# First attention's values split over two steps, second attention's queries scaled ahead of the last sums, shared tiles in pairs

**Trace summary.** How to read it: one execution, slowest core, us unless ns; L and a number is a source line. 1 busy time by engine, 2 the same in 40 slices (tenths; PEclk the granted TensorE clock), 3 DMA queues, 4 the chain that set the end, 5 groups by cost and what they waited for, 6 DMA issues and landing times.

```text
span 1213.8 us, 16300 instructions
## 1 busy us (share of the span) xinstructions
PE 953.3 (79%) x5499; PEld 794.4 (65%) x5499; DVE 721.6 (59%) x1685; ACT 430.7 (35%) x809; POOL 279.5 (23%) x225
## 2 busy tenths in 40 slices
PE   5998998989986630576767755777868999999998
PEld 3876867867865520465656632544547989999898
DVE  7267667577478989222222468988986445444343
ACT  4546455454563410111111104355354232332322
POOL 0323303304300000588888720101100000000000
PEclk9999998999989765777787857887869999999899
DMA  8004000000000141578887655000000000000000
GB/s 293 4 1 150 2 1 1 1 1 1 1 1 1 44 123 41 121 167 181 177 184 165 115 132 204 1 3 1 1 1 1 1 18 2 1 17 0 18 1 18
DMA packets 58945, 66.48 MB, mean 55 GB/s; under 512 B 5069, under 2 KB 55687, under 8 KB 58119
## 3 DMA queue, kind: packets, MB, share of 16 engines
q1 hardware_dynamic: 45236, 46.45, 12.4%
q0 software_dynamic: 12288, 18.88, 8.8%
q10 hardware_dynamic: 1363, 0.37, 0.1%
HBM read 48.13 MB, written 17.56 MB: 54 GB/s over the span
## 4 chain that ended last, share of the span: by engine, by line
PE 49%; DVE 19%; issue 13%; DMA 6%; ACT 6%; POOL 6%; ACTq 0%; DVEq 0%; POOLq 0%
PE bank L2039 12%; PE bank L2065 7%; PE bank L1737 4%; DMA acc<-y,dst_now 4%; PE bank L1692 4%; PE bank L1722 3%; PE bank L1926 3%; POOL acc L507 2%; PE bank L2050 2%; DMA xg<-table,src_now 2%; POOL q_lo L486 2%; POOL xg L497 2%; DVE cand L919 2%; PE bank L1713 2%; DVE keyT L922 2%
## 5 line engine op out<-in xcount | busy, mean ns | idle before, releaser
L2039 PE MATMUL bank<-gu_hi,xnT_split 128*128 128x352 f32 x640 | 164.0, 330 | 4.9 <-DVE soft L1235 3.7
L486 POOL TENSOR_TENSOR q_lo<-soft,q_hi 128x512 fp32r<-128x512 f32 x64 | 93.2, 1456 | 237.5 <-ACT soft L1373 237.3
L2039 PEld LDWEIGHTS bank<-gu_hi,xnT_split 128*128 128x128 f32 x640 | 114.7, 192 | 5.6 <-DVE soft L1235 4.0
L507 POOL DMA_INDIRECT acc<-y,dst_now x64 | 102.6, 1603 | 26.8 <-issue 18.3
L2039 PE MATMUL bank<-gu_lo,xnT_split 128*128 128x352 f32 x320 | 104.6, 327 | 0.0
L1235 DVE SCALAR_TENSOR_TENSOR soft<-sg,combine_w,bank 128x176 f32<-128x176 f32 x160 | 56.4, 395 | 70.1 <-PE bank L2039 64.2
L726 DVE COPY qT<-bank 128x512 f32<-128x512 f32 x64 | 44.2, 691 | 88.5 <-PE bank L1737 87.4
L497 POOL DMA_INDIRECT xg<-table,src_now x64 | 64.1, 1002 | 116.8 <-DVE src_now L952 97.6
L972 DVE TENSOR_SCALAR y<-bank,xg 128x256 f32<-128x256 f32 x64 | 28.0, 480 | 103.7 <-PE bank L1854 103.7
L1581 ACT ACTIVATE sg<-bank 128x352 f32<-128x352 f32 x80 | 37.0, 464 | 127.4 <-PE bank L2039 123.3
L1841 PEld LDWEIGHTS bank<-xgT,w_gu 128*88 128x88 f32 x512 | 76.1, 194 | 6.8 <-issue 4.3
(11 more groups left out here) (270 smaller groups left out, 2224.0 us busy)
## 6 DMA issues: line engine op xcount, KB each, us to landing
w_gu<-in_L_ffn_w_gu SPq DMA_DIRECT2D x32, 352.0 KB
w_dn<-in_L_ffn_w_down SPq DMA_DIRECT2D x32, 176.0 KB
acc<-zeros SPq DMA_DIRECT2D x2, 2176.0 KB
acc_rows<-acc SPq DMA_DIRECT2D x8, 512.0 KB, 5.0
gu<-in_L_gu SPq DMA_DIRECT2D x1, 3520.0 KB, 14.7
table<-xw SPq DMA_DIRECT2D x4, 640.0 KB, 3.4
wo<-in_L_xattn_Wo SPq DMA_DIRECT2D x2, 1024.0 KB, 15.5
wq<-in_L_xattn_Wq SPq DMA_DIRECT2D x1, 2048.0 KB, 17.8
```

The lines of the kernel that those rows point to most:

```text
L486: pool.tensor_tensor(q2_lo[:, h % 3, :], q2[h % 2], q2_hi[:, h % 3, :], ALU.subtract).then_inc(q2_split, 1)
L507: pool.indirect_dma_start(acc[e], bass.IndirectOffsetOnAxis(ap=dst_now[:, q, e:e + 1], axis=0), y[:, q, e, :], None, compute_op=ALU.add).t ...
L2039: mm = pe.matmul(b[:, 0:2 * F1], v[:, c, j * P:(j + 1) * P], w[:, c, p, o, :], start=(n == 0), stop=(n == len(terms) - 1))
```

**Timings so far.**

| what | before |
| --- | --- |
| median of 3 executions | 1215.48 us (1213.35 to 1218.72) |
| the profiled execution | 1215.52 us, span 1213.8 us |
| TensorE, VectorE, ScalarE, GpSimd busy in the span | 953.3, 721.6, 430.7, 279.5 us |
| second attention, 785 to 820 us: TensorE, VectorE, ScalarE busy of 35 us | 28.10, 30.83, 17.53 us |
| VectorE's chain for the row roots in one group of the second attention (L604 to L584) | from 784.23 to 788.41 us |
| one pair of values, three copies on ScalarE (L1312, L1313, L1314), median of one | 591, 378, 367 ns |

**Computes.**

```python
# layer 0, attention: 16 heads of 128, 64 keys for each of 8 batches
q = rmsnorm((layernorm(x) @ Wq).reshape(B, 256, 16, 128), gq)
k = rmsnorm((ctx @ Wk).reshape(B, 64, 16, 128), gk)
v = (ctx @ Wv).reshape(B, 64, 16, 128)
x = x + tanh(g_xattn[0]) * (softmax(q k^T / sqrt(128)) v @ Wo)
# layer 0, experts: 8 of 64 routed, and a shared MLP whose product sh_h is made earlier
x = x + tanh(g_ffn[0]) * (routed(layernorm(x)) + sh_h @ sh_down)
# layer 1, attention: 16 heads of 16, 48 keys and 16 more with weights of their own
q = ln(layernorm(x) @ Wq + bq);  k = ln(y_main @ Wk + bk);  k_dca = ln(y_dca @ Wk_dca + b)
ctx = softmax(q k^T / 4) v + softmax(q k_dca^T / 4) v_dca
x = x + tanh(g_xattn[1]) * (ctx @ Wo + bo)
# layer 1: 2 of 8 experts and a shared MLP, the last stage of the program
```

**Modification.** In the first attention a step makes only four of its eight value pairs at its end; the other four follow the first two heads of the next step (in the last step all eight stay). The context's transposes move from the start of the step behind its fifth head. The next tokens are scaled ahead of the copy of the norms, the key squares follow the key copies and use a part of `raw` instead of `attnT`, and TensorE does the keys and the token transposes ahead of the last output product. In the second attention the inverse roots of the token norms are taken together with those of the queries and keys (`rows=G`); keys and queries are scaled ahead of the sums of the last two tiles; the scores of the next group are spread over the end of the pass, with the first two tiles' maxima and exponentials ahead of the next pass; ScalarE's loop is written out. The shared tiles go two to a bank and are added two at a time.

```diff
-                pool.wait_ge(t_ring.free, T4 + TA * i + (2 if i is first_group else 4))
+                pool.wait_ge(t_ring.free, T4 + TA * i + (2 if i is first_group else 0))
...
-            def key_norm(back):
-
-                qr.evacuated(dve, back)
-                ch.add(dve.tensor_tensor(ksq[:], ksb[:], ksb[:], ALU.mult))
-                ch.wait()
-                ch.add(dve.tensor_reduce(kstat[:, 0, :], ksq[:], AX.X, ALU.add))
-                ch.wait()
+            def key_squares(par):
+
+                ksq = raw[:, par, 0:2, :].rearrange("p j (h d) -> p (j h) d", d=D0)
+                qr.evacuated(dve)
+                ch.add(dve.tensor_tensor(ksq, ksb[:], ksb[:], ALU.mult))
+                ch.wait()
+                dve.sem_inc(wait_done, 1)
+                ch.add(dve.tensor_reduce(kstat[:, 0, :], ksq, AX.X, ALU.add))
+                ch.wait()
+
+            def key_scale():
+
                 ch.add(dve.tensor_scalar(kstat[:, 0, :], kstat[:, 0, :], 1.0 / D0, EPS0, ALU.mult, ALU.add))
...
+                if not last:
+                    row_apply(i + 1)
                 dve.wait_ge(q_norm, 2 * i + 1)
                 dve.tensor_copy(n_rows[:], n_bank[0:H0, :]).then_inc(n_copied, 1)
                 if not last:
                     keys_in()
+                    key_squares((i + 1) % 2)
                 if not first_:
                     out(3)
                 dve.wait_ge(q_norm, 2 * i + 2)
                 ch.add(dve.tensor_scalar(qvar[:], n_bank[:, 0:G * H0], 1.0 / D0, EPS0, ALU.mult, ALU.add))
                 if not last:
-
-                    row_apply(i + 1)
-                    key_norm(1)
+                    key_scale()
                     split_tokens(i + 1)
...
-            def deviation(squared, lo=0, hi=QK):
+            def deviation(squared, lo=0, hi=QK, rows=0):
+
+                if rows:
+                    ch.add(dve.tensor_scalar(qk1_stat[:, 0, hi:hi + rows], mv[:, :, 1], EPS0, None, ALU.add))
                 dve.wait_ge(q1_squared, squared)
                 v = qk1_stat[:, 0, lo:hi]
                 ch.add(dve.tensor_reduce(v, qk1_sq[:, lo:hi, :], AX.X, ALU.add))
                 ch.wait()
                 ch.add(dve.tensor_scalar(v, v, 1.0 / D1, EPS1, ALU.mult, ALU.add))
                 ch.wait()
-                inverse_root(qk1_stat[:, 1, lo:hi], v, hi - lo)
+                inverse_root(qk1_stat[:, 1, lo:hi + rows], qk1_stat[:, 0, lo:hi + rows], hi + rows - lo)
...
-            def attention(i, norm, last):
-
-                ch.at(ATT_BASE + FRONT_CHAIN + NORMED_CHAIN + ATT_CHAIN * i)
+            def attention(i, norm):
+
+                ch.at(ATT_START + ATT_CHAIN * i)
                 qr.at(Q4 + QA, QA, i)
-                soft2_front(i, 0)
-                soft2_front(i, 1)
                 soft2_back(i, 0)
                 soft2_front(i, 2)
                 soft2_back(i, 1)
-                if not last:
-                    project_keys((i + 1) % 2)
-                else:
-                    split_weights(0)
+                project_keys((i + 1) % 2)
+                soft2_front(i, 3)
+                project_queries()
+                row_stats(norm)
+                deviation(i + 3, rows=G)
+                attention_out(i, 0)
+                scale_keys()
+                scale_queries()
+                soft2_back(i, 2)
+                soft2_back(i, 3)
+                attention_out(i, 1)
+                row_apply(norm, qk1_stat[:, 1, QK:QK + G])
+                attention_out(i, 2)
+                soft2_front(i + 1, 0)
+                soft2_front(i + 1, 1)
+                attention_out(i, 3)
+                assert ch.k == ATT_CHAIN, ch.k
+
+            def last_attention(i):
+
+                ch.at(ATT_START + ATT_CHAIN * i)
+                soft2_back(i, 0)
+                soft2_front(i, 2)
+                soft2_back(i, 1)
+                split_weights(0)
                 soft2_front(i, 3)
                 soft2_back(i, 2)
-                if not last:
-                    project_queries()
-                else:
-                    split_xn(0)
-                    split_weights(1)
+                split_xn(0)
+                split_weights(1)
                 soft2_back(i, 3)
-                if not last:
-                    deviation(i + 3)
                 attention_out(i, 0)
-                if not last:
-                    scale_keys()
-                    scale_queries()
-                else:
-                    split_weights(2)
+                split_weights(2)
                 attention_out(i, 1)
-                if not last:
-                    row_stats(norm)
-                    row_roots(EPS0)
-                else:
-                    split_weights(3)
+                split_weights(3)
                 attention_out(i, 2)
-                if not last:
-                    row_apply(norm)
-                else:
-                    split_weights(4)
+                split_weights(4)
                 attention_out(i, 3)
-                assert last or ch.k == ATT_CHAIN, ch.k
+                assert ch.k == LAST_CHAIN, ch.k
...
             def shared_out(i):
-                for j in range(G):
-                    residual(NG + i, j, i, 2)
+                for half in range(2):
+                    dve.wait_ge(o_full, G * (NG + i) + 2 * half + 2)
+                    xj = x[:, G * i + 2 * half:G * i + 2 * half + 2, :]
+                    dve.scalar_tensor_tensor(out=xj, in0=o_banks[half][:].rearrange("p (j d) -> p j d", j=2),
+                                             scalar=gates[:, 2:3], in1=xj, op0=ALU.mult,
+                                             op1=ALU.add).then_inc(o_read, 2)
 
             project_keys(0)
             shared_out(0)
+            shared_out(1)
             deviation(1, G * H1, QK)
             scale_keys()
-            for i in range(1, NG):
-                shared_out(i)
+            shared_out(2)
+            shared_out(3)
             dve.wait_ge(o_read, 2 + 2 * NT)
             add_up(0)
             dve.wait_ge(acc_used, NA)
             normed(0, EPS0)
             add_up(1)
+            dve.wait_ge(acc_used, 2 * NA)
+            row_stats(1)
+            add_up(2)
             project_queries()
+            row_roots(EPS0)
             deviation(2, 0, G * H1)
             scale_queries()
-            dve.wait_ge(acc_used, 2 * NA)
-            normed(1, EPS0)
-            for i in range(2, NG):
-                add_up(i)
+            row_apply(1)
+            add_up(3)
             dve.wait_ge(acc_used, NA * NG)
             assert ch.k == 1 + FRONT_CHAIN + NORMED_CHAIN + KEYS_CHAIN
-            ATT_BASE += KEYS_CHAIN
+            soft2_front(0, 0)
+            soft2_front(0, 1)
+            ATT_START = ATT_BASE - 1 + ch.k
             with dve.Fori(0, NG - 2) as i:
-                attention(i, i + 2, False)
-            attention(NG - 2, 0, False)
-            attention(NG - 1, None, True)
+                attention(i, i + 2)
+            attention(NG - 2, 0)
+            last_attention(NG - 1)
...
-            def values_in():
-                for p in range(8):
+            def values_in(p0, p1):
+                for p in range(p0, p1):
...
+                sr.at(S_PREP - (0 if first_ else 4), S_STEP, i)
                 tr.at(T_PREP - (0 if first_ else T_HEADS), T_STEP, i)
-                if not last:
-                    context_in((i + 1) % 2)
...
+                    if not first_ and h < 2:
+                        values_in(4 + 2 * h, 6 + 2 * h)
+                    if not last and h == 4:
+                        context_in((i + 1) % 2)
                     if not first_ and h in outs:
                         attn_out(outs[h])
                     if not first_ and h in exps:
...
                     if h >= 3 and h % 2:
                         scores_out((h - 3) // 2)
                 scores_out(H0 // 2 - 1)
-                values_in()
                 if not last:
                     tokens_in()
+                values_in(0, 8 if last else 4)
+                if not last:
                     keys_in()
...
             def attention(i, last):
                 sr.at(S4 + SA, SA, i)
                 tr.at(T4 + TF, TA, i)
-                def exponential(j):
-                    act.wait_ge(shifted, NT + 2 * (G * i + j) + 2)
-                    act.activation(soft[:, j, :], soft[:, j, :], ACT.Exp).then_inc(exp_done, 1)
-
                 def attn_out(j):
                     for g in range(2):
                         act.activation(attnT[:, j % 2, 4 * g:4 * g + 4, :], tr.read(act)[:].rearrange(
...
                 def round_weights(p):
                     act.activation(gu_hi[:, :, p], gu1[:, :, p], ACT.Copy).then_inc(w_rounded, 1)
 
-                exponential(0)
-                exponential(1)
                 if not last:
                     front(i + 1)
+                    attn_out(0)
+                    exponential2(i, 2)
+                    attn_out(1)
```

(174 more changed lines are left out.)

**Effect.** The edit hardly moved the run time (-0.43%).

| | before | after |
| --- | --- | --- |
| median | 1215.48 us (1213.35 to 1219.09, 7 executions) | 1210.8 us (1208.68 to 1213.01, 7 executions) |
| ratio to before | | 0.9957, 95% interval 0.9941 to 0.9974 |
| the profiled execution | span 1213.8 us | 1213.01 us, span 1210.9 us |

The change is faster by 0.4%; 2.6% (1184 us) was forecast. The page of the changed kernel, its head and part 1: almost the same busy times as before.

What follows compares the result with a forecast made beforehand. No engine full where the change acts; chains across engines set the pace, VectorE nearly its limit in the second attention. 13.5, 15 and 4 us sum to 32.5 us, so 1183 us; likeliest 1184 us, range 1170 to 1201.

Steps and rivals of the forecast that it cites:

- 13.5 us in the first attention: First attention: reordered steps save 4.5 us at each of three boundaries, 13.5 us in all.
- 15 us in the second attention's three passes: Second attention: each group falls from 43.47 us to 38.5 us, taken as three times 5 us.
- 4 us in the shared tiles and the start of the second attention: Shared tiles added in pairs, halving round trips, and last sums moved behind the first scores: 4 us sooner.
- 6.5 us at each boundary: First attention: key norm 3.7 to 4.5 us sooner, released ScalarE and context another 1.5 to 2.5 us.
- 2 us for the moved value copies: First attention: value copies come back on ScalarE, whose squares gate the first scores; 2 us taken back a boundary.
- its 3.67 us product: First attention: one output product of 3.67 us follows a step's last scores, ahead of the next keys.
- 38.5 us: Second attention: estimated time of one group after the change, against 43.47 us before, with VectorE nearly its limit.
- 3 us for the token norms' roots: Second attention: dropping a separate chain of twelve small operations, 4.18 us in the first group, saves 3 us.
- 2.68 us for the first exponential: Second attention: fills VectorE's 2.68 us wait for the first exponential, behind score copies and a table load.
- the two terms: Second attention: 3 us from dropping the row roots' separate chain, and VectorE's filled wait of 2.68 us.
- the strongest way to the other side: First-attention value copies stall TensorE; second attention gets new waits at TensorE's lower clock: about 1222 us; slower 0.03.

**Why the prediction failed in the second attention and held in the first.**

The forecast was 1184 us, from a sum of 32.5 us: 13.5 us in the first attention, 15 us in the second attention's three passes, 4 us in the shared tiles and the start of the second attention. Measured were 1210.8 us, outside the forecast's range of 1170 to 1201 us. The step that failed is the passes' 15 us; they lost 14.3 us instead.

**Main cause of the measured outcome: the changed order of the second attention leaves a gap in TensorE's work with little work behind it, and TensorE's granted clock falls to half for the chain that closes each pass.** A pass takes one group of four tiles through the softmax (maxima, exponentials, sums) and prepares the next group's keys and queries. The queries are now scaled ahead of the last two tiles' sums, so TensorE has neither tiles nor queries to transpose while VectorE works out the roots: of the 4 us from 757.6 to 761.6 it is busy for 0.69 us, and from 761.6 to 777.6 its granted clock is 0.50, that is the lower of its two levels, 1.2 GHz. Before, it stood 2.84 us ahead of 780.64, and the clock was 0.85 and 0.72 in the next two windows of 4 us and 1.00 behind them. Eight transposes take 1.97 us in the slow stretch instead of 1.09 us, and from the third tile's transposes to the next group's first maximum it takes 11.8 us (766.35 to 778.19). A pass takes 48.4 us instead of 43.5 us, and three passes give back 14.3 us of the 17.9 us gained ahead of them. Shown by one run: with six matmuls of constants in TensorE's two idle stretches, and the order untouched, the clock stayed at 1.00, that stretch took 7.3 us (765.93 to 773.24), a pass 42.9 us, and the kernel 1194.3 us, 16.5 us less; the three passes account for 16.2 us of it (144.7 to 128.6). The Trainium skill (TensorE: Matmul & The Clock Gate, Part 1, "What's actually happening") says that the throttled rate is the engine's default and that activity releases it; the trace agrees, with 0.50 behind the idle stretch and 1.00 with the stretch filled.

**The rival, the order alone, does not carry the loss.** With the first two tiles' scores ahead of the third tile's transposes, and the gap unfilled, a pass took 45.2 us on average and the kernel 1206.2 us; with the gaps filled as well, 1196.9 us, not less than with the filling alone. Moving the scores shortens the slow chain at half clock; with the gaps filled it only moves VectorE's wait to the last output (4.17 us). Nor do the slow products beside GpSimd carry it: the third tile's takes 2.96 us in the changed kernel and still 2.71 us with the gaps filled, where a pass takes 42.9 us.

**First attention: right, with the sum 1.6 us too high.** The forecast had 6.5 us at each boundary between two groups, less 2 us for the moved value copies. From the last scores to the next first query it took 21.0, 25.0 and 24.3 us before and 17.9, 17.9 and 17.3 us after: 3.2, 7.1 and 7.0 us less. The first boundary gives less because the first step has no output product in front of its keys, which the forecast overlooked (its 3.67 us product was counted at all three). The heads of the next step, from the first query to the last scores, grew by 2.2, 1.3 and 1.3 us. In all the last scores ended 11.9 us sooner.

**Shared tiles and start: right in sign, 5.2 us instead of 4.** The lead grew from 12.8 us at the end of the experts to 17.9 us at the first sum of the passes.

**The passes: forecast 38.5 us, and that step failed twice.** It took VectorE for nearly the limit (30.83 us busy of 35), so it counted VectorE's work saved (3 us for the token norms' roots) and its wait filled (2.68 us for the first exponential). First, the forecast's 38.5 us gave TensorE's new gap no cost, which is the main cause above. Second, even at full clock a pass of the changed order takes 42.9 us, only 0.6 us under the 43.5 us of before, with VectorE busy for 36.3 us of it. What stands in the way is the chain from the scaling over transposes, contexts, outputs, scores and copies to the next maxima. Before, the token norms' statistics and roots (782.28 to 788.41) ran while TensorE worked on that chain, and VectorE waited only 0.25 us for the next output behind them. With the scaling put back behind the last sums, the orders of before on TensorE and ScalarE, and the joint roots, early maxima and unrolled loop of ScalarE kept, that chain took as long as before without the roots in it: 10.8 us from the scaling to the next first maximum (780.41 to 791.21 before, 768.08 to 778.88 here), with VectorE waiting 3.47, 1.20 and 1.94 us for what it had earlier filled with work. TensorE was busy for 10.2 and 10.5 of these 10.8 us, at a mean clock of 0.84 and 0.79; how long this chain takes at full clock was not tried.

```profile
780.41 1.55 DVE L1034 TENSOR_TENSOR qk<-qk,qk_stat 128x256 f32<-128x256 f32 x2
...
788.67 0.48 DVE L1074 SCALAR_TENSOR_TENSOR x<-bank,gates,x 128x256 f32 x1 [0.25 <-PE bank L1979]
...
791.21 0.95 DVE L1056 TENSOR_REDUCE small<-soft 128x16 f32<-128x768 f32 x1 [0.38 <-ACT soft L1483]
```

The same kernel shows in its first pass what the two terms were worth. From the first maximum to the next sum it took 5.0 us instead of 7.8 us, so the filled wait came as forecast. But the statistics now stand ahead of the scaling, and from the first sum to the scaling it took 27.0 us instead of 24.9 us, so the roots' 3 us turned into a loss of 2.1 us. In all a pass took 42.8 us and the kernel 1198.8 us.

So in the profiled executions three passes took 144.7 us where 115.5 us was forecast: 16.2 us of the 29.2 us are the clock, and 13.1 us are the estimate of 38.5 us for what is a pass of 42.9 us. The medians miss by 27 us only, since the start did 0.4 us better and the profiled execution of the changed kernel is 2.2 us above its median. Why the passes of before, with a clock of 0.84 to 0.92, are hardly longer than those at 1.00 was not taken apart: filling their gaps was not tried.

The forecast did name the lower clock, as a part of the strongest way to the other side (1222 us), but gave a slower kernel 3% in all and tied it to a stall in the first heads, which stayed within the 2 us taken back but for 0.2 us. What came, a change within half a per cent, had 4%.

**What to carry to other kernels.**

When a reorder moves work of one engine ahead, list what TensorE has to do in that time: a gap can cost not only itself but the clock of the chain behind it, here 5.4 us a pass for gaps of 3.8 and 2.6 us. Look for it in the granted clock of short windows, and test it with a few matmuls of constants into a bank that is written over anyway, no longer than the gap: six gave 16.5 us, thirteen only 2.4 us (4.2 us in the passes). Look also at what follows the gap: with the scaling put back, TensorE stood even longer, 4.97 us, but behind it the clock was 1.00 again from 773.4 us, some 5 us after its work began (768.31); in the changed kernel that took 19 us (760.65 to 779.6). There TensorE was busy for 1.97, 2.56 and 3.50 us in the three windows of 4 us from 761.6, with the scaling put back for 3.95 of the 4 us from 769.4; that this is the reason was not tested. And do not count work that is taken off a busy engine before seeing which wait stood behind it; the roots that ran in the shadow of TensorE's chain were free.

**What the runs showed of the hardware.**

Useless work made a pass shorter: 3.70 us and 1.98 us of matmuls of constants took it from 48.4 to 42.9 us. Putting the scaling back behind the sums, with the orders of before on TensorE and ScalarE, gave as much: three passes took 128.6 us either way.

Some operations of GpSimd and VectorE take longer in this stage when they run side by side. In the changed kernel the third tile's product on VectorE runs beside GpSimd's key blocks; it takes 2.96 us where the fourth tile's takes 1.29 us, and the key blocks 4.94 us instead of 4.04 us:

```profile
762.25 4.94 POOL L549 TENSOR_TENSOR k_blocks<-k1T,head_mask 128x512 f32<-128x512 f32 x4 [65.32 <-ACT k1T L1497]
763.34 2.96 DVE L1079 TENSOR_TENSOR soft<-soft,small 128x768 f32<-128x768 f32 x2
```

With thirteen matmuls of constants the key blocks came later (768.53), and it was the fourth tile's product (769.74) that took 2.84 us, the third's (766.83) 1.29 us. Before, the same blocks ran beside the token roots, where two operations took 0.97 us instead of 0.17 us. The Trainium skill (SBUF — State Buffer, "SBUF: two separate sides") says that an operation of VectorE with two inputs in SBUF and one of GpSimd that reads SBUF lock the same pair of ports against each other; the product's 2.96 us agrees in its direction.
